# The first expert layer: from all experts for every token to rows sorted into blocks by expert

**Profile.** One profiled execution on the slowest core, in us unless ns is written; L12 is line 12 of the kernel. 1 busy time (PEld: TensorE's weight loads), 2 busy tenths in 40 slices (PEclk: granted clock), 3 DMA queues, 4 the chain that ended last, 5 costly groups with the idle time before them and its releaser, 6 DMA issues. The chain is left out here.

```text
span 6655.1 us, 67422 instructions
## 1 busy us (share of the span) xinstructions
PE 4641.9 (70%) x20004; PEld 2377.4 (36%) x20004; DVE 4707.7 (71%) x10618; ACT 2813.3 (42%) x5449; POOL 2754.2 (41%) x1955
## 2 busy tenths in 40 slices
PE   4301001989996888986789888379578888478884
PEld 2200001554553333332233333246334433344443
DVE  6699997554344999997699999622377665645556
ACT  3222221111113666663666665244134444177780
POOL 0389986000002888876688787213221110000000
PEclk7655555999998999999899999689778898699996
DMA  0100000000001444443244444313222221054430
GB/s 30 62 0 0 1 0 15 0 20 6 0 0 36 137 143 139 144 138 127 96 145 149 143 147 147 119 59 113 78 80 82 61 69 34 22 79 71 71 49 32
DMA packets 252879, 473.11 MB, mean 71 GB/s; under 512 B 33215, under 2 KB 166782, under 8 KB 252286
## 3 DMA queue, kind: packets, MB, share of 16 engines
q1 hardware_dynamic: 246398, 452.28, 23.2%
q0 software_dynamic: 6144, 16.79, 0.8%
HBM read 408.02 MB, written 60.95 MB: 70 GB/s over the span
## 5 line engine op out<-in xcount | busy, mean ns | idle before, releaser
L1567 POOL TENSOR_TENSOR bw_G<-bw_G,bw_Cs 128x1024 f32<-128x1024 f32 x256 | 611.1, 2391 | 193.7 <-DVE bw_G L1636 192.3
L1567 POOL TENSOR_TENSOR fw_G<-fw_G,fw_Cs 128x1024 f32<-128x1024 f32 x256 | 610.8, 2389 | 193.7 <-DVE fw_G L1636 192.2
L1636 DVE TENSOR_TENSOR_SCAN bw_G<-bw_dA,bw_B 128x1024 f32<-128x1024 f32 x256 | 584.8, 2284 | 32.1 <-ACT bw_dA L1419 6.6
L1636 DVE TENSOR_TENSOR_SCAN fw_G<-fw_dA,fw_B 128x1024 f32<-128x1024 f32 x256 | 584.8, 2284 | 31.0 <-ACT fw_dA L1419 5.1
L1271 PE MATMUL bw_py<-bw_G,ident 128*128 128x512 f32 x1024 | 493.3, 605 | 6.8 <-POOL bw_G L1567 5.5
L1271 PE MATMUL fw_py<-fw_G,ident 128*128 128x512 f32 x1024 | 491.5, 603 | 6.4 <-POOL fw_G L1567 5.1
L2976 DVE CUSTOM_DVE_ANT_0 causal_prob<-causal_far,causal_pscore 128x384 f32<-128x384 f32 (+3 forms) x512 | 243.6, 486 | 276.4 <-PE causal_pscore L2739 274.9
L478 PE MATMUL scan_pk<-ident,qkv 64*128 64x64 f32 x384 | 51.9, 317 | 542.8 <-ACT scan_kqv L506 509.8
L1419 ACT ACTIVATE fw_dA<-fw_delta,fw_A 128x511 f32<-128x511 f32 x512 | 335.0, 716 | 155.7 <-DVE fw_G L1636 155.1
L1419 ACT ACTIVATE bw_dA<-bw_delta,bw_A 128x511 f32<-128x511 f32 x512 | 334.9, 717 | 152.4 <-DVE bw_G L1636 151.7
L523 ACT ACTIVATE scan_seen<-scan_states 128x1024 f32<-128x1024 f32 x128 | 131.1, 1024 | 617.4 <-DVE scan_states L635 470.6
(11 more groups left out here) (483 smaller groups left out, 11424.5 us busy)
## 6 DMA issues: line engine op xcount, KB each, us to landing
fw_Cs<-c_rows SPq DMA_DIRECT2D x256, 512.0 KB, 3.7
bw_Cs<-c_rows SPq DMA_DIRECT2D x256, 512.0 KB, 3.7
lsh_stack<-lsh_query_parts SPq DMA_DIRECT2D x256, 128.0 KB, 3.1
causal_stack<-qk_parts SPq DMA_DIRECT2D x256, 128.0 KB, 6.9
lsh_others<-lsh_angles SPq DMA_DIRECT2D x64, 256.0 KB, 3.9
qk_parts<-causal_parts SPq DMA_DIRECT2D x24, 512.0 KB, 4.1
sorted_x<-scan_blank SPq DMA_DIRECT2D x2, 4992.0 KB, 24.0
moe_xs<-sorted_x SPq DMA_DIRECT2D x78, 128.0 KB, 2.2
```

The source lines that it names most:

```text
L1567: pool.tensor_tensor(G[:, s % REUSE, :, :], G[:, s % REUSE, :, :], Cs[:, s % RING, :, :], ALU.mult).then_inc(hc_ready, 1)
L1636: dve.tensor_tensor_scan(flat(G[:, s % REUSE, :, :]), flat(dA[:, s % RING, :, :]), flat(B[:, s % 2, :, :]), 0.0, ALU.mult, ALU.add).then_i ...
```

**Starting point.**

| what | before |
|---|---|
| time, median of 3 runs | 6654.17 us (6653.45 to 6660.53) |
| the profiled execution: its time, its span | 6656.93 us, 6655.1 us |
| TensorE busy (share of the span) | 4641.9 us (70%) |
| VectorE busy | 4707.7 us (71%) |
| ScalarE busy | 2813.3 us (42%) |
| GpSimd busy | 2754.2 us (41%) |
| mean DMA rate over the span | 71 GB/s |
| mean granted TensorE clock | 0.85 |

**Reference program.**

```python
def _L0_ffn_ref(x, router_w, wg_r, wu_r, wd_r, wg_s, wu_s, wd_s):
    ...
    gs = jnp.einsum('td,ndm->tnm', flat, wg_s)
    us = jnp.einsum('td,ndm->tnm', flat, wu_s)
    out = jnp.einsum('tnm,nmd->td', jax.nn.silu(gs) * us, wd_s)
    logits = (flat @ router_w).astype(jnp.float32)
    probs = jax.nn.softmax(logits, axis=-1)
    weights, indices = jax.lax.top_k(probs, TOP_K)
    weights = weights / (weights.sum(axis=-1, keepdims=True) + 1e-09)
    ...
    comb = jnp.sum(jax.nn.one_hot(indices, N_ROUTED, dtype=x.dtype) * weights[..., None], axis=1)
    g = jnp.einsum('td,edm->tem', flat, wg_r)
    u = jnp.einsum('td,edm->tem', flat, wu_r)
    h = jax.nn.silu(g) * u
    h = h * comb[:, :, None]
    out = out + jnp.einsum('tem,emd->td', h, wd_r)
```

**Change tried.**

`fused_moe_layer` is replaced by `sorted_moe_layer`. Its loop runs over 80 units: first 32 tiles of 128 tokens for the shared experts, then 48 pairs of blocks of 128 sorted rows, 24 pairs for each half of the tokens. Each block has the weights of its own expert, whose number the TensorE program reads from SBUF. VectorE computes the statistics of all 32 tiles ahead of the loop. The routing has five steps on VectorE: `shift` (the largest logit is taken off), `choose` (best two of 16 for 16 tiles), `mark_chosen` (one-hot rows and weights), `assign` (place of each expert in the list) and `number_slots` (place of each row). For the first half they stand at units 0 to 3, for the second at units 21 to 28. GpSimd scatters rows to the sorted list and gathers results from it, 128 rows an instruction, 32 instructions for each half and direction. VectorE combines the first half's rows at units 64 to 78 and the second half's after the loop. The list in DRAM grows from 39 to 48 blocks of 128 rows, and the semaphores of scatters and gathers of both expert layers are now held by `Core`. The diff, cut to its core:

```diff
-        self.sorted_x = [nc.dram_tensor(f"sorted_x{h}", ((NT + 7) * P, DIM), F32, kind="Internal").ap() for h in range(2)]
+        self.sorted_x = [nc.dram_tensor(f"sorted_x{h}", ((NT + 16) * P, DIM), F32, kind="Internal").ap() for h in range(2)]
+        self.scattered, self.gathered = ({layer: [ctx.enter_context(nc.semaphore(f"{layer}_{n}{i}")) for i in range(2)] for layer in ("moe0", "moe1")}
+                                         for n in ("scattered", "gathered"))
...
-def fused_moe_layer(core, router_dram, wg_dram, wu_dram, wd_dram, spread_dram):
+def sorted_moe_layer(core, router_dram, wgu_dram, wd_dram, shared_dram, shared_down_dram):
...
+    H = H2 // 2
+    S2 = shared_dram.shape[1]
+    S = S2 // 2
+    SC = S // P
+    HALVES, PICKS, PAIR = 2, 2, 2
+    TILES = NT // HALVES
+    ROWS = BATCH // HALVES
+    BLOCKS = PICKS * TILES + E
+    PAIRS = BLOCKS // PAIR
+    ALL = HALVES * PAIRS
+    UNITS = HALVES * (TILES + PAIRS)
+    RING = 4
+    SUBS = 2
+    AT_NORMAL, AT_TURN, AT_LOGITS, AT_EXPS = (1, 3), (4, 8, 12, 16), (17, 18, 19, 20), 22
+    AT_COUNTS = (1, 26)
+    AT_ROUTE = ((0, 0, 0, 2, 3), (21, 23, 24, 27, 28))
+    AT_COMBINE, PIECES, SPACING = 64, 3, 4
     name = "moe0"
...
+        xn = sb("xn", [P, HALVES, TILES, DIM])
+        xT = sb("xT", [P, ROWS, KC, SEQ])
...
+        OWN = TILES + TPB
+        ysh = sb("ysh", [P, OWN, DIM])
+        got = sb("got", [P, 2, TPB, PICKS, DIM])
...
+        pt, px, pg = ps("pt", [P, KC, SEQ]), ps("px", [P, SEQ]), ps("pg", [P, SEQ])
+        ph, py = ps("ph", [P, 2, SEQ]), ps("py", [P, 2, SEQ])
...
+            def load(r):
+                if r % PAIRS == 0:
+                    sp.wait_ge(scattered[r // PAIRS], 16 * PICKS * TILES)
+                wait_from(sp, block_turned, r - RING + 1)
+                sp.dma_start(xs[:, r % RING, :, :], rows_of(sorted_x, r)).then_inc(block_loaded[r % RING], 16)
+            for r in range(ALL):
+                load(r)
...
+            def scatter(h):
+                pool.wait_ge(slots_ready, h + 1)
+                pool.wait_ge(xn_ready, ROWS * (h + 1))
+                for t in range(TILES):
+                    for i in range(PICKS):
+                        pool.indirect_dma_start(sorted_x[h], bass.IndirectOffsetOnAxis(ap=sloti[:, h, i, t:t + 1], axis=0),
+                                                xn[:, h, t, :], None).then_inc(scattered[h], 16)
+            def gather(u):
+                h = u // ROWS
+                if u % ROWS == 0:
+                    for i in range(RING):
+                        pool.wait_ge(block_stored[i], 16 * len(range(i, PAIRS * (h + 1), RING)))
+                wait_from(pool, got_free, u - 1)
+                for j in range(TPB):
+                    for i in range(PICKS):
+                        t = u % ROWS * TPB + j
+                        pool.indirect_dma_start(got[:, u % 2, j, i, :], None, sorted_y[h],
+                                                bass.IndirectOffsetOnAxis(ap=sloti[:, h, i, t:t + 1], axis=0)).then_inc(gathered[u % 2], 16)
+            for h in range(HALVES):
+                scatter(h)
+            for u in range(BATCH):
+                gather(u)
...
+            def expert_of(r, i):
+                n = PAIR * (r % PAIRS) + i
+                return bass.ds(pe.value_load(own[0:1, r // PAIRS, n:n + 1], min_val=0, max_val=E - 1), 1)
...
+            def turn_block(r):
+                pe.wait_ge(block_loaded[r % RING], 16 * (r // RING + 1))
+                if r == 0:
+                    pe.wait_ge(shifted, 1)
+                wait_from(pe, block_copied, r)
+                for i in range(PAIR):
+                    for k in range(KC):
+                        at_col = (i * KC + k) * P
+                        last = pe.transpose(px[:, at_col:at_col + P], xs[:, r % RING, i, k * P:(k + 1) * P], core.ident[:, :])
+                last.then_inc(block_turned, 1)
+            def up(n):
+                wait_from(pe, h_made, n - 1)
+                if tile_of(n) is not None:
+                    t = tile_of(n)
+                    g, j = t // TPB % ROWS, t % TPB
+                    pe.wait_ge(xT_ready, t // TPB + 1)
+                    for k in range(KC):
+                        last = pe.matmul(ph[:, n % 2, :], xT[:, g, k, j * P:(j + 1) * P], ws[:, k, :], start=k == 0, stop=k == KC - 1)
                 else:
+                    r = pair_of(n)
+                    if r % PAIRS == 0:
+                        pe.wait_ge(slots_ready, r // PAIRS + 1)
+                    pe.wait_ge(block_copied, r + 1)
+                    for i in range(PAIR):
+                        e = expert_of(r, i)
                         for k in range(KC):
+                            last = pe.matmul(ph[:, n % 2, i * H2:(i + 1) * H2], xsT[:, r % 2, i, k, :], wgu[:, e, k, :], start=k == 0, stop=k == KC - 1)
+                last.then_inc(up_ready, 1)
+            def turn_hidden(n):
+                pe.wait_ge(h_made, n + 1)
+                wait_from(pe, h_ready, n)
+                wide = P if tile_of(n) is not None else H
+                for c in range(SC):
+                    last = pe.transpose(pg[0:wide, c * P:(c + 1) * P], hs[:, n % 2, c * wide:(c + 1) * wide], core.ident[:, :])
+                last.then_inc(h_turned, 1)
+            def down(n):
+                pe.wait_ge(h_ready, n + 1)
+                wait_from(pe, y_copied, n - 1)
+                if tile_of(n) is not None:
+                    for c in range(SC):
+                        last = pe.matmul(py[:, n % 2, 0:DIM], hT[:, n % 2, c, :], wsd[:, c, :], start=c == 0, stop=c == SC - 1)
+                else:
+                    for i in range(PAIR):
+                        e = expert_of(pair_of(n), i)
+                        last = pe.matmul(py[:, n % 2, i * DIM:(i + 1) * DIM], hT[0:H, n % 2, i, :], wd[:, e, :],
+                                         start=True, stop=True)
+                last.then_inc(y_ready, 1)
             pe.wait_ge(router_loaded, 16)
+            turn_input(0)
+            for u in range(1, ROWS):
+                turn_input(u)
+                logits(u - 1)
+            logits(ROWS - 1)
+            pe.wait_ge(shared_loaded, 16 * 2)
+            pe.wait_ge(consts, 8)
+            for n in range(UNITS):
+                if n + 1 < UNITS and pair_of(n + 1) is not None:
+                    if pair_of(n + 1) == 0:
+                        pe.wait_ge(w_loaded, 16 * (KC + 1))
+                    turn_block(pair_of(n + 1))
+                up(n)
+                if n > 0:
+                    turn_hidden(n - 1)
+                if n > 1:
+                    down(n - 2)
+                if n in AT_TURN:
+                    turn_input(ROWS + AT_TURN.index(n))
+                if n in AT_LOGITS:
+                    logits(ROWS + AT_LOGITS.index(n))
+                if n in AT_COUNTS:
+                    counts(AT_COUNTS.index(n))
...
+            def bend(n):
+                act.wait_ge(up_ready, n + 1)
+                wait_from(act, h_made, n - 1)
+                if tile_of(n) is not None:
+                    done = act.activation(sg[:, n % 2, :], ph[:, n % 2, 0:S], ACT.Silu)
+                else:
+                    done = act.activation(sg[:, n % 2, 0:PAIR * H].rearrange("p (i h) -> p i h", i=PAIR),
+                                          ph[:, n % 2, 0:PAIR * H2].rearrange("p (i h) -> p i h", i=PAIR)[:, :, 0:H], ACT.Silu)
+                done.then_inc(bent, 1)
+            def copy_hidden(n):
+                act.wait_ge(h_turned, n + 1)
+                wait_from(act, y_ready, n - 1)
+                high = P if tile_of(n) is not None else H
+                act.activation(hT[0:high, n % 2, :, :], pg[0:high, 0:SC * P].rearrange("p (c n) -> p c n", c=SC), ACT.Copy).then_inc(h_ready, 1)
+            def take(n):
+                act.wait_ge(y_ready, n + 1)
+                if tile_of(n) is not None:
+                    t = tile_of(n)
+                    if t == OWN:
+                        act.wait_ge(scattered[0], 16 * PICKS * TILES)
+                    to = ysh[:, t, :] if t < OWN else xn[:, 0, t - OWN, :]
+                    act.activation(to, py[:, n % 2, 0:DIM], ACT.Copy).then_inc(y_copied, 1)
+                else:
+                    r = pair_of(n)
+                    wait_from(act, block_stored[r % RING], 16 * (r // RING))
+                    act.activation(ys[:, r % RING, :, :], py[:, n % 2, :].rearrange("p (i d) -> p i d", i=PAIR), ACT.Copy).then_inc(y_copied, 1)
+            def store(n):
+                if pair_of(n) is not None:
+                    r = pair_of(n)
+                    act.wait_ge(y_copied, n + 1)
+                    act.dma_start(rows_of(sorted_y, r), ys[:, r % RING, :, :]).then_inc(block_stored[r % RING], 16)
+            for sub in range(SUBS):
+                normalise(0, sub)
+                for u in range(ROWS // SUBS * sub, ROWS // SUBS * (sub + 1)):
+                    copy_input(u)
             exps(0)
```

(293 more changed lines are left out.)

106 lines of the change are left out of this document (36 added, 70 removed).

**After the run.** Run time went down by 2.3%.

The time is 6506.53 us (median of 4 runs, 6496.1 to 6511.2), against 6656.23 us for the kernel before beside it: a ratio of 0.9772, 95% interval 0.9755 to 0.9789, so about 150 us less. The first expert layer takes 419.4 us (1486.9 to 1906.3) in place of 584. The next two fences answer to the earlier trace rows and have its columns. The first is the window of the whole layer in the changed kernel, the second has the windows of its four stages: start, shared tiles, pairs, tail.

What follows compares the result with a forecast made beforehand. TensorE's stream was taken to bound the 584 us layer. Start 45, shared tiles 118, pairs 158 and tail 62 sum to 383 us, 201 less: 6453 us forecast, between 6410 and 6510.

Steps and rivals of the forecast that it cites:

- Start and shared tiles: First expert layer: all tiles' statistics and first routing come first, 45 us; then 32 shared tiles with additions, 118 us.
- The 28 us added: Shared tiles: allowance for the second half's turning, its logits and VectorE's routing steps, which hold the products back.
- the forecast's 90 us of shared products: Shared tiles: 1.72 + 0.22 + 0.86 = 2.8 us each at the second expert layer's paces, 32 tiles.
- Pairs of sorted blocks: Products and transposes 2.4 to 3.1 us a pair; 3.3 taken with expert numbers read first, 158 us for 48.
- Tail: After the last pair: stores, 32 gathers, four rows of combining; 62 us, against 73 in the second layer.
- Other layers: Outside the first expert layer: no change given; the layer's 201 us less was taken off the whole time.
- The stream of the products at the paces of the second expert layer: Sorted pairs: transposes 0.44 and 0.22, products up 0.9 to 1.6, products down 0.86; 2.4 to 3.1 us a pair.
- Scatters and the first half's gathers: First expert layer: claimed to hide behind the products; no term of their own in the sum.
- The way to a slower kernel that was named: Gaps keep TensorE's clock near 0.58 and pairs wait on expert numbers: products 560 us instead of 276, time about 6740.

**Why the prediction was right in direction and its gain too large.**

**The main cause.** The kernel became faster because TensorE no longer multiplies every token by all 16 routed experts. Its busy time in this layer fell from 551 to 306 us, and the layer from 584 to 419 us. Of the 551 us, 307 were products up, 162 products down and 90 the small product that spreads the tokens' weights over the hidden units, which the sorted layer does without. That products left out shorten this layer was shown apart from the sorting: with half of the products up left out of the kernel before, TensorE's busy time there fell by 124 us and the layer by 99 us. The sorting costs something beside the products: the last 65 us of the new layer are a tail of gathers and combining, in which TensorE is busy for 4 us. The start, 31 us, is not all the sorting's: the kernel before had its first 512-wide product 20 us after the layer began.

**Where the forecast's sum went wrong.** The forecast was 201 us less (6453 us), and 150 us less was measured (6506.5 us, inside the stated range of 6410 to 6510 but close to its upper end). The four terms of the sum, and a fifth that it took as nothing, came out in the trace as follows:

- *Start and shared tiles: forecast 45 + 118 = 163 us, measured 31 + 113 = 144 us.* The forecast put the whole first routing ahead of the first product for a shared expert. In the trace that product starts at 1518, and only the multiplication behind it on VectorE waits for the routing, which TensorE feels as 6 us of waits. The 28 us added to the forecast's 90 us of shared products, for the second half's turning and routing, were about right (113 - 90 = 23).
- *Pairs of sorted blocks: forecast 48 x 3.3 = 158 us, measured 210 us.* This is the step that failed. The forecast had seen that expert numbers are read before the products, and gave them 0.2 us in a pair over the dearest stream of 3.1 us, a price that no row showed. The second expert layer, from which it took its paces, reads such numbers too, twice a block, and its loads are as long (kernel before):

```profile
L1833 PEldq TENSOR_LOAD <-moe_own x156: 295/302/583, 4359.9 to 4721.5; - x156
```

There a block has 4.1 us of products and turnings for two readings, and they stand without a gap: TensorE was busy for all of the 100 us from 4600 to 4700. Here a pair has 2.4 to 2.8 us for four. A reading (a load from SBUF, arithmetic, an assertion and the address) takes 0.52 us by the medians, the product behind it needs the number, and what was sent before is soon used up. With fixed expert numbers in place of the readings a pair took 2.76 us instead of 4.5, the pairs 135 instead of 210 us, and the kernel 6422 us instead of the changed kernel's 6491 beside it. With each number read once, kept in a register and used for the products up and down alike, the pairs took 147 us and the kernel 6427 us. So the four readings cost about 70 us, and the repeated half of them, ahead of the products down, nearly all of it.
- *Tail: forecast 62 us, measured 65 us.* GpSimd's 32 gathers start at 1849, some 4 us after the last product down, and go out every 1.25 us.
- *Other layers: forecast no change, measured 14 us more between the two profiles.* The layer became 165 us shorter but the span only 150 us. Some 10 us of that lie in the bucket attention layer, with the same code and a granted clock of 0.85 instead of 0.87. It took 869 and 871 us in two profiles of the changed kernel, but 864 us with fixed experts, 859 us with numbers read once, and 860 us before. It follows something other than the sorting, perhaps where the layer meets the changes of the clock; that is only argued, and not settled.

The misses add up to 52 + 3 + 14 - 19 = 50 us, against the 51 us by which the gain fell short. That the time still lay inside the range is in part luck: without the 19 us by which the start and the shared tiles had been put too high, it would have been about 6525 us, outside. The changed kernel measured once more, beside the kernels with fewer readings, took 6491 us, 166 us less than the kernel before.

**What the forecast had right.** The stream of the products at the paces of the second expert layer: 2.4 to 3.1 us was forecast for a pair without readings, and 2.76 us was measured when they were taken out. Scatters and the first half's gathers did hide behind products: in the pairs the trace names no wait of TensorE for anything but "issue". The way to a slower kernel that was named, a clock of about 0.58 in the products, did not come; the clock was 0.87 in the pairs and 0.96 in the shared tiles. Its second half, waiting on expert numbers, did come: the pairs took 52 us more than forecast, about a quarter of the forecast gain.

The gaps in the pairs have no releaser but "issue" in the trace, and they went when the readings did. The Trainium skill, page "Perfetto Trace Analysis", section "Sequencer Loop", has each engine's sequencer read one instruction after the other, push an engine's instruction into its queue, and start executing a control instruction in its own code. The trace agrees in what it shows: while a load of 0.98 us that began at 1704.68 was under way, the turning of the hidden units ahead of it still started, at 1704.85, and the product down behind it started at 1706.11, when the load was over. That product needs the number, so no run here shows whether one that doesn't need it could have been sent meanwhile. The 192 loads of such numbers from SBUF took 301 ns by the median and 293 ns at the least. The Trainium skill, page "DMA: Bandwidth & Descriptors", section "Latency and other measured facts", gives a floor of about 600 ns for a `tensor_load`. Here the measurement differs from the page, and it decides: a whole reading takes 516 ns by the medians, of which the load is the largest part.

**What to carry to other kernels.**

In this kernel an operand whose place is read from memory cost time in the engine's program, and it was hidden only where enough products were queued ahead: 4.1 us of them hid two readings, 2.4 us did not hide four. So count the readings against the products between them, and not against another stage where they happened to be free. Read each number once, keep it in a register, and use it for every product of that block. When a profile shows an engine idle on "issue", ask the trace for the lines that only load registers: the profile does not count them as busy.

**What the hardware showed that was not expected.**

- The loads of the numbers were not all alike: most took 0.30 us, but the first one ahead of the products down began at 1704.68 in the pair shown and took 0.98 us; the longest took 1.089 us. Why was not settled; with each number read once the median of the loads left was 0.39 us, and the longest took 1.041 us.
- The granted clock was 0.87 in the pairs with four readings, where TensorE had gaps, and 1.00 with two readings or none. Yet the lower level added little to the gaps. The pair below (changed kernel) is at the lower level but for its end; its products are slower, the gap marked "issue" is gone, and it takes 1654.18 - 1649.72 = 4.46 us, against 4.52 us for the pair at full clock from 1703.00. The pair ahead of it, wholly at the lower level, took 5.18 us (from 1644.54). At 4.52 us each the 48 pairs would have come to 217 us, no less than the 210 measured with both levels in them.

```profile
1649.72 1.11 PE L1070 MATMUL moe_px<-ident,moe_xs 128*128 128x128 f32 x4
1650.63 1.91 PE L1089 MATMUL moe_ph<-moe_wgu,moe_xsT 128*128 x8
1652.34 0.63 PE L1097 MATMUL moe_pg<-ident,moe_hs 128*64 128x128 f32 x2
1652.90 1.35 PE L1109 MATMUL moe_py<-moe_wd,moe_hT 64*128 x4
1654.18 0.66 PE L1070 MATMUL moe_px<-ident,moe_xs 128*128 128x128 f32 x4
```

- With the readings gone the same loads and stores went through in 135 us instead of 210, at 229 GB/s with the gathers beside them against 148, and no wait for them appeared on TensorE.
